# A graph network with a routed FFN on one core: a half unit of GpSimd moved, one-hots dealt anew, TensorE's and the routing's order changed

### Which function is being tuned?

```python
feat = concat([n_f[edge_src], n_f[edge_dst]], axis=1)          # n_f = layernorm(x)
e_f  = concat([relu(feat[:128] @ W_hh + b), relu(feat[128:768] @ W_oo + b), relu(feat[768:] @ W_ho + b)])
logit = (e_f @ W_a + b_a)[:, 0]
m   = segment_max(logit, edge_dst)                             # maximum of each destination
ex  = exp(logit - m[edge_dst])
den = segment_sum(ex, edge_dst);  alpha = ex / den[edge_dst]
z_f = segment_sum(alpha[:, None] * n_f[edge_src], edge_dst)
x   = x + concat([relu(concat([n_f, z_f], 1)[:64] @ W_hn + b), relu(...[64:] @ W_on + b)])
h = layernorm(x) @ hasher_w.T;  sim = h @ keys.T               # 256 keys
vals, idx = top_k(sim, 4);  w = softmax(vals)
for k in range(4):                                             # each key has its own 1024x32 and 32x1024
    out += w[k] * (silu(x_n @ values_down[idx[k]]) @ values_up[idx[k]])
x = x + out * scale
```

### Which lines change?

Six edits in the order of the file. (1) `ACT_WINDOWS` falls from 64 to 56, and ScalarE makes 32, 16 and 8 windows around its two halves of unit 15 (before 24, 20 and 20). (2) GpSimd makes three `head_src`, waits for the end of VectorE's split of the maxima (`segrows_ready`), makes the half unit, and then the other three. (3) L1165 and L1166 become one instruction, which gives the negative difference, and exp takes it with scale -1. (4) VectorE's order within the pairs changes a little. (5) VectorE makes the second half of the first down subtraction ahead of its wait for `sim`; the routing is made for the first 16 columns, and for the other 240 after the split of group 0's turned values; loop index 1 is written out ahead of the loop. (6) TensorE's products of units 12 and 13 are dealt in single chunks around the chain's steps, and the turn of group 0 stands ahead of chunk 4 of the second down product.

```diff
-ACT_WINDOWS = 64
+ACT_WINDOWS = 56
...
@@ gpsimd
             nc.gpsimd.memset(ones[:], 1.0).then_inc(pool_chain, 1)
-            for i in range(HEAD):
+            def head_source(i):
                 nc.gpsimd.tensor_scalar(head_src[:, i, :], iota16[:], idx_col[:, 0, i:i + 1], None,
                                         ALU.is_equal).then_inc(headsrc_ready, 1)
+            for i in range(3):
+                head_source(i)
             pool.wait_ge(hi_ready[0], 15)
+            pool.wait_ge(segrows_ready, 1)
             nc.gpsimd.tensor_tensor(half(wlo, 0, 0), half(raw, 0, 0), half(whi, 0, 0).bitcast(F32), ALU.subtract)\
                 .then_inc(lo_ready[0], 1)
+            for i in range(3, HEAD):
+                head_source(i)
@@ scalar
-            nc.scalar.activation(ex[:], peak[:], ACT.Exp).then_inc(ex_ready, 1)
+            nc.scalar.activation(ex[:], peak[:], ACT.Exp, scale=-1.0).then_inc(ex_ready, 1)
...
-            window_destinations(0, 24)
+            window_destinations(0, 32)
             hi(1, 7, parts=(0,))
-            window_destinations(24, 44)
+            window_destinations(32, 48)
             hi(1, 7, parts=(1,))
-            window_destinations(44, ACT_WINDOWS)
+            window_destinations(48, ACT_WINDOWS)
@@ vector
-            link(nc.vector.tensor_scalar(peak[:], peak[:], ba_b[:, 0:1], None, ALU.add))
-            nc.vector.tensor_tensor(peak[:], logit[:], peak[:], ALU.subtract).then_inc(diff_ready, 1)
+            nc.vector.scalar_tensor_tensor(out=peak[:], in0=peak[:], scalar=ba_b[:, 0:1], in1=logit[:],
+                                           op0=ALU.add, op1=ALU.subtract).then_inc(diff_ready, 1)
...
             head_destination(1)
+            window_destinations(1)
+            head_destination(2)
             dve.wait_ge(lo_ready[0], 15)
             lo(0, 7, parts=(1,))
-            window_destinations(1)
-            head_destination(2)
             head_destination(3)
             window_destinations(2)
             head_destination(4)
+            window_destinations(3)
             lo(1, 7, parts=(0,))
-            window_destinations(3)
             window_destinations(4)
...
             nc.vector.tensor_copy(hT_sb[:], bank(1)[0:2 * PD, 0:N]).then_inc(hT_copied, 1)
+            lo(1, SLOT_W, down=True, parts=(1,))
             dve.wait_ge(sim_done, 1)
...
             last.then_inc(top_ready, 1)
-            lo(1, SLOT_W, down=True, parts=(1,))
             dve.wait_ge(top_ready, 1)
...
-                link(nc.vector.tensor_scalar(route[:, t, :], iota[:], topf[:, t, 0:1], tope[:, t, 0:1],
-                                             ALU.is_equal, ALU.mult))
...
+            def routes(cols):
+                for t in range(NT):
+                    link(nc.vector.tensor_scalar(route[:, t, cols], iota[:, cols], topf[:, t, 0:1], tope[:, t, 0:1],
                                                  ALU.is_equal, ALU.mult))
+                    for k in range(1, TOPK):
+                        link(nc.vector.tensor_scalar(rtmp[:, t, cols], iota[:, cols], topf[:, t, k:k + 1],
+                                                     tope[:, t, k:k + 1], ALU.is_equal, ALU.mult))
+                        link(nc.vector.tensor_tensor(route[:, t, cols], route[:, t, cols], rtmp[:, t, cols], ALU.add))
...
+            routes(slice(0, GX))
             weigh(0)
-            lo(0, SLOT_W + 1)
-            with dve.Fori(1, NG - 1) as g:
+            lo(0, SLOT_W + 1, parts=(0,))
+            gT_lo_part(0)
+            lo(0, SLOT_W + 1, parts=(1,))
+            routes(slice(GX, XP))
+            weigh(1)
+            lo(1, SLOT_W + 1, down=True)
+            lo(0, SLOT_W + 2)
+            with dve.Fori(2, NG - 1) as g:
@@ tensor
+            def both_slice(first_bank, aT, at, u, k, start=False, stop=False):
...
             both_parts(0, nT, 0, 12, start=True, parts=(0,))
             node_bias(0, 3, NH, start=False)
+            both_slice(0, nT, 0, 12, 2)
             pe.wait_ge(seg_done, COLS)
...
             last.then_inc(seg_turned, 1)
-            both_parts(0, nT, 0, 12, parts=(1,))
+            both_slice(0, nT, 0, 12, 3).then_inc(used[0], 1)
...
                              start=True, stop=True).then_inc(seg_spread, 1)
+            both_slice(0, nT, 0, 13, 0)
             pe.wait_ge(segrows_ready, 1)
...
             last.then_inc(blocks_peaked, 1)
-            both_parts(0, nT, 0, 13)
+            both_slice(0, nT, 0, 13, 1).then_inc(used[1], 1)
+            both_parts(0, nT, 0, 13, parts=(1,))
...
-                    if within and c == C - 2:
+                    if within and c == C // 2:
                         within()
```

More of the change, by code:

```diff
@@ L1274, in _ @@
                 link(nc.vector.tensor_scalar(tope[:, t, 0:TOPK], tope[:, t, 0:TOPK], tsum[:, t, 1:2], None, ALU.mult))
-                link(nc.vector.tensor_scalar(route[:, t, :], iota[:], topf[:, t, 0:1], tope[:, t, 0:1],
-                                             ALU.is_equal, ALU.mult))
-                for k in range(1, TOPK):
-                    link(nc.vector.tensor_scalar(rtmp[:, t, :], iota[:], topf[:, t, k:k + 1], tope[:, t, k:k + 1],
+            def routes(cols):
+                for t in range(NT):
+                    link(nc.vector.tensor_scalar(route[:, t, cols], iota[:, cols], topf[:, t, 0:1], tope[:, t, 0:1],
                                                  ALU.is_equal, ALU.mult))
-                    link(nc.vector.tensor_tensor(route[:, t, :], route[:, t, :], rtmp[:, t, :], ALU.add))
+                    for k in range(1, TOPK):
+                        link(nc.vector.tensor_scalar(rtmp[:, t, cols], iota[:, cols], topf[:, t, k:k + 1],
+                                                     tope[:, t, k:k + 1], ALU.is_equal, ALU.mult))
+                        link(nc.vector.tensor_tensor(route[:, t, cols], route[:, t, cols], rtmp[:, t, cols], ALU.add))
             def weigh(g):
@@ L1580, in unit_ready @@
                 pe.wait_ge(lo_ready[u % 2], 2 * (u // 2) + j + 1)
+            def both_slice(first_bank, aT, at, u, k, start=False, stop=False):
+                s, c = u % 2, 4 * (u % 2) + k
+                if k % 2 == 0:
+                    unit_ready(u, k // 2)
+                for g in range(2):
+                    for n, w in enumerate((w_hi, w_lo)):
+                        last = nc.tensor.matmul(bank(first_bank + g), aT[:, c, at:at + P],
+                                                w[s][:, c % 4, g * HALF:(g + 1) * HALF],
+                                                start=start and c == 4 * s and n == 0,
+                                                stop=stop and c == C - 1 and n == 1)
+                return last
             def both_parts(first_bank, aT, at, u, start=False, stop=False, parts=(0, 1), consume=True):
@@ L1585, in both_parts @@
                 for j in parts:
[L1586 to L1593, removed]
+                    for k in (2 * j, 2 * j + 1):
+                        last = both_slice(first_bank, aT, at, u, k, start, stop)
                     if consume:
```

### What does the profiler show before the change?

The page is one execution under the profiler, slowest core; times in us unless marked ns, Lnnn a source line. Parts: engine busy times, 40 slices in busy tenths (PEclk is TensorE's granted clock), DMA queues, the critical chain, the costliest instruction groups (busy, mean ns, idle before and its releaser), DMA issues.

```text
span 737.5 us, 9610 instructions
## 1 busy us (share of the span) xinstructions
PE 699.4 (95%) x3313; PEld 550.0 (75%) x3313; DVE 503.0 (68%) x697; ACT 383.7 (52%) x502; POOL 226.7 (31%) x334
## 2 busy tenths in 40 slices
PE   3999998998989899999998999999999999999998
PEld 3877776786655556587877888888888888888886
DVE  5898689399999999758887435645346554456453
ACT  3753989676755554738454433543324534345440
POOL 3292668799876885600500000000000000000000
PEclk9999999999999999999999999999999999999999
DMA  8785321422000005508555366444664535654411
GB/s 315 278 337 185 159 103 69 172 114 115 2 1 1 0 2 192 219 1 310 172 202 204 140 227 216 135 184 148 227 227 156 180 145 202 227 188 153 178 50 58
DMA packets 50059, 114.22 MB, mean 155 GB/s; under 512 B 2245, under 2 KB 35397, under 8 KB 44906
## 3 DMA queue, kind: packets, MB, share of 16 engines
q1 hardware_dynamic: 49418, 112.95, 41.9%
q0 software_dynamic: 160, 0.66, 0.2%
q10 hardware_dynamic: 448, 0.20, 0.1%
HBM read 112.74 MB, written 1.05 MB: 154 GB/s over the span
## 4 chain that ended last, share of the span: by engine, by line
PE 62%; POOL 14%; DVE 9%; ACT 7%; issue 5%; DMA 1%; DVEq 0%; SPq 0%; ACTq 0%; POOLq 0%
PE ps L1354 18%; PE ps L1356 17%; PE ps L1355 17%; POOL peak L547 5%; POOL pen L552 4%; POOL oh_src L549 4%; PE ps L1324 3%; DVE wlo L841 2%; ACT oh_dst L754 2%; PE ps L1590 2%; ACT chunk_col L663 2%; ACT whi L605 2%; ACT chunk_gap L658 1%; POOL wlo L558 1%; PE ps L1345 1%
## 5 line engine op out<-in xcount | busy, mean ns | idle before, releaser
L841 DVE TENSOR_TENSOR wlo<-raw,whi 128x2048 fp32r<-128x2048 f32 x99 | 224.4, 2290 | 63.3 <-ACT whi L605 62.5
L605 ACT ACTIVATE whi<-raw 128x2048 fp32r<-128x2048 f32 x104 | 196.0, 1912 | 85.8 <-PE ps L1356 64.7
L1354 PE MATMUL ps<-whi,nT 128*128 128x512 f32 x392 | 157.0, 400 | 0.2 <-ACT act_g L797 0.2
L1356 PE MATMUL ps<-wlo,nT 128*128 128x512 f32 x392 | 152.9, 390 | 0.0
L1355 PE MATMUL ps<-whi,nT 128*128 128x512 f32 x392 | 152.9, 390 | 0.0
L1033 DVE SCALAR_TENSOR_TENSOR ps<-ps,xt 128x1024 f32<-128x1024 f32 x80 | 97.3, 1227 | 2.3 <-PE ps L1380 1.3
L1354 PE MATMUL ps<-whi,gT_hi 128*128 128x512 f32 x240 | 93.5, 390 | 1.8 <-issue 1.8
L1356 PE MATMUL ps<-wlo,gT_hi 128*128 128x512 f32 x240 | 93.5, 389 | 0.0
L1355 PE MATMUL ps<-whi,gT_lo 128*128 128x512 f32 x240 | 93.4, 389 | 0.0
L1288 DVE TENSOR_TENSOR gw<-act_g,route 128x512 f32<-128x512 f32 x32 | 20.7, 689 | 105.1 <-ACT act_g L805 105.1
L1354 PEld LDWEIGHTS ps<-whi,nT 128*128 128x128 f32 x392 | 73.6, 188 | 18.5 <-issue 3.6
(11 more groups left out here) (270 smaller groups left out, 940.8 us busy)
## 6 DMA issues: line engine op xcount, KB each, us to landing
raw<-n_L_ffn_values_down_dram SPq DMA_DIRECT2D x16, 2048.0 KB, 8.1
raw<-in_L_ffn_values_up_dram SPq DMA_DIRECT2D x16, 2048.0 KB, 7.4
raw<-in_L_gnn_W_hh_dram SPq DMA_DIRECT2D x8, 1024.0 KB, 8.8
raw<-in_L_gnn_W_oo_dram SPq DMA_DIRECT2D x8, 1024.0 KB, 6.0
raw<-in_L_gnn_W_ho_dram SPq DMA_DIRECT2D x8, 1024.0 KB, 4.7
raw<-in_L_gnn_W_hn_dram SPq DMA_DIRECT2D x8, 1024.0 KB, 4.7
raw<-in_L_gnn_W_on_dram SPq DMA_DIRECT2D x8, 1024.0 KB, 4.8
xt<-in_x_dram SPq DMA_DIRECT2D x4, 512.0 KB, 7.3
```

The source lines that it names most:

```text
L605: nc.scalar.activation(half(whi, s, j, down), half(raw, s, j, down), ACT.Copy)\
L841: nc.vector.tensor_tensor(half(wlo, s, j, down), half(raw, s, j, down), half(whi, s, j, down).bitcast(F32), ALU.subtract)\
L1354: nc.tensor.matmul(o, a_hi, b_hi, start=start, stop=False)
L1356: return nc.tensor.matmul(o, a_hi, b_lo, start=False, stop=stop)
```

### What were the times without the change?

| | us |
|---|---|
| median of the timed runs | 741.45 |
| the profiled execution | 739.22 |
| its span | 737.5 |
| TensorE busy | 699.4 (95%) |
| VectorE busy | 503.0 (68%) |
| ScalarE busy | 383.7 (52%) |
| GpSimd busy | 226.7 (31%) |
| loop of the experts, from about | 380 to the end |

### What did the forecast say?

TensorE was taken to bound the kernel, so only its waits pay: -1.9 us at the pairs and -2.1 at the loop's entry sum to -4.0, 741.45 to 737.4 us, range 736.2 to 739.7.

### Did it help?

Run time went down by 0.56%.

The kernel after takes 736.82 us (median of 6 runs, 736.08 to 739.39), the kernel before 741.45 beside it: ratio 0.9944, 95% interval 0.9929 to 0.996, or 4.15 us less (3.0 to 5.3). The ratio is that of the means, 737.30 and 741.42; the medians lie 4.6 apart. 737.4 was forecast.

What follows compares the result with a forecast made beforehand.

Steps and rivals of the forecast that it cites:

- two gains: Pairs' last four groups begin earlier, -1.9 us (bounds -1.05 and -2.6); loop's entry earlier, -2.1 (bounds -0.7 and -2.35).
- Half unit and merged instruction: Maxima's chain: half unit starts earlier, merged instruction waits for its end; gain 2.0 us if blocked, 2.6 if free.
- two rows in doubt: Profile rows disagreeing on GpSimd contention: `pen` took 2.47 us under two-input L841; two-input L1186 took 1.22 with `nf` begun.
- Cast: Behind the exponentials: cast L1168 meets a `head_src`; 0.15 us counted, at worst 0.93.
- TensorE's order: Products moved around the maxima's chain: chain loses 0 to 0.3 us, 0.05 taken; clock's fall may vanish, counted 0.
- Deal: One-hots in the pairs: window number 56 ready at the same sum as before, so nothing gained at windows 48 to 55.
- rival 4: Pairs: TensorE's idle time grows to some 3 us, clock falls and stays at 0.50, costing 8 us; 745.4, chance 0.04.
- Rival 1: Front lost through `head_src` waits or a clock fall ahead of windows 48 to 55, loop's entry kept; 739.2, chance 0.11.
- Entry: Loop's entry: narrow routing and earlier turn let `up(0)` start at 391.7 instead of 393.83; -2.1 us.
- delay of `silu`: Ahead of the routing: VectorE's moved lower half makes ScalarE's `silu` L797, and TensorE behind it, 0.21 us later.
- Rival 2: Loop's entry: 14 narrow routing instructions cost 0.47 instead of 0.25, TensorE waits 1.4 us for `gw`; 738.8, chance 0.08.
- The other 240 columns: Routing queued behind the weight unit's second half: 6.2 us, 390.8 to 397.0, costing nothing with 3 us to spare.

Runs made afterwards that it cites:

- e8: Kernel before with only the two instructions L1165 and L1166 merged, GpSimd's half unit left in place; one run, 739.82 us beside 740.62 for the kernel before.
- e2: Kernel before with only GpSimd's half unit moved and the two instructions merged; 0.9984 of the kernel before (0.997 to 0.9998), -1.2 us.
- e4: Kernel before with only TensorE's products of units 12 and 13 dealt around the chain of the maxima; 0.9995 of the kernel before (0.9982 to 1.0008).
- e9: Changed kernel with TensorE's products of units 12 and 13 back in their old order; 0.9934 of the kernel before (0.9917 to 0.9951).
- e3: Kernel before with only the one-hots dealt anew (56 windows on ScalarE in 32, 16, 8; VectorE's order as changed); 1.0013 of the kernel before (1.0 to 1.0025).
- e7: Changed kernel run again, nothing edited; 0.9937 of the kernel before (0.9921 to 0.9952).
- e11: Changed kernel run once more, nothing edited; 0.9945 of the kernel before (0.993 to 0.996).
- e6: Changed kernel with ScalarE's last windows ahead of its last half unit (32, half, 24, half); 0.9928 of the kernel before (0.9915 to 0.994), median 735.11 us.
- e10: Changed kernel with ScalarE's last windows ahead of its last half unit, run again; 0.9913 of the kernel before (0.9898 to 0.9928), median 734.18 us.

### Why was the prediction right?

The forecast's two gains are the two that came, each with the mechanism named. Step by step:

- *Half unit and merged instruction.* Held to the half unit's end, as taken: 2.0 of the bounds 2.0 and 2.6, and it measured 2.15. Of the two rows in doubt e8 bears out the first for a half unit: 80 columns with two SBUF inputs took 2.69 us beside GpSimd's two-input subtraction and 0.71 where it began 0.6 before that ended. The Trainium skill ("SBUF — State Buffer", "Who interferes with whom") says so for a VectorE instruction with two SBUF inputs; both runs agree. L1161 and its like, with one input in PSUM, took 0.84 beside the half unit, as they did before. L1165, with one tensor and a column of `b_a`, was held as long (2.64), so that it takes two inputs is not shown; nor does a run explain why L1186 took just 1.22 beside `nf`.
- *Cast.* 0.15 was counted for a `head_src` beside it; it took 0.22 against 0.20. With that the front came to 2.14 at the first one-hot instead of 1.85, and e2 shows 2.1 at the end of the pairs.
- *TensorE's order: 0.* e4 and e9 show 0 within their errors. The fall at 285 to 288 us stands in 4 of 6 profiles with the old order (not in e3 and e9) and in none of 7 with the new: it went away and paid nothing.
- *Deal: worth nothing at windows 48 to 55.* Right in its sum (307.00 instead of a forecast 306.6, with 0.72 of that from ahead of the mark; e3 29.59 after T against 29.61). What I missed is that TensorE comes to these windows sooner, and so waits longer at one place: 0.79 ahead of windows 40 to 47 became 1.66 ahead of 48 to 55. I had it as rival 4's "some 3 us" with 8 us behind it, at 4 in 100. I also read 308.49 in the kernel before as a wait for ScalarE. No wait stands there: TensorE had three products of its own from 307.60 to 308.56. The groups of windows 40 to 47 and 48 to 55 begin 1.97 apart, as do those of 48 to 55 and 56 to 63 in e7 and e11, where ScalarE had finished its windows by then. So in the kernel before the rows do not tell ScalarE's limit from TensorE's own pace.
- *Rival 4.* Its sign, the granted clock of 0.50 after 300 us, did come, in 3 of 5 profiles with this deal (after, e3, e9) and in none of 8 where the wait was shorter or gone. But it ended within the pairs or soon behind them, between 311.7 and 316 us: last pairs 34.89, against 33.23 and 33.10 of the same kernel without it, so 1.7 us and not 8; in e9, by 33.78, 0.6. It never turned the sign. Rival 1 named the same fall and priced it as the front lost: so it was in the first profile, where 0.48 of 2.21 was left, but not in e7 and e11. That a fall lasts some 3.5 us was in the profile, and I used it against the rival; in the kernel after this one lasted 6.8.
- *Entry.* 2.6 from the second down product to `up(0)`, where the forecast had 2.31, and 2.1 with the delay of `silu` taken off. The delay was half of the 0.21: TensorE's wait there went from 0.20 to 0.29. The other 0.3 is the turn and the products behind it: the turn came 4.89 behind the second down product (forecast 5.0) and `up(0)` 6.36 behind the turn (forecast 6.5), both without a wait. The narrow routing took 14 instructions in 3.9 us (380.28 to 384.19), 0.28 each against 0.25, which cost nothing since TensorE had until 386.3. Rival 2 falls with it. The other 240 columns and `weigh(1)` were waited for by nobody.
- *The sum.* 4.0 forecast, 4.15 measured (4.7 and 4.1 in the repeats). The parts alone add to 2.1 + 1.2 - 1.0 + 0.4 = 2.7; each has an error of about 1, so a sum of 4 is not excluded, but whether the parts help one another is open. By the traces both terms were forecast too small: 2.2 instead of 1.9 at windows 48 to 55, and 2.6 instead of 2.1 at the entry, together 4.8. That the time came within 0.2 of the forecast is partly luck; the interval allows 3.0 to 5.3.
- *What a single profile hid.* The execution of before was 2.23 under its median, and I carried that difference over unchanged. Its clock fell nowhere ahead of the mark (see the last section), and TensorE's products waited under 0.1 for the weight unit at 344.75, but 0.4 to 2.5 for the same unit in all twelve other profiles (1.2 in after, 2.5 in e7). "Elsewhere TensorE runs without a gap worth naming" passed over that wait, where the weight load stood for 0.51. Read alone, the two profiles show a third of the gain.

Open stays what decides whether the clock falls behind a wait of 1.66 us: the same wait, in the same kernel, was followed by a fall once and by none twice.

### What carries over to other kernels?

When a chain instruction of 80 columns takes 2.6 us, look for what ran on GpSimd until its very end; moving that work under instructions that read PSUM was worth 1.9 of a wait of 2.4 here, and merging two instructions only the cheap one. When several consumers wait for one producer, put side work behind the last item that is wanted at once, not between (one moved line: 0.7 us in e6, not clear of the noise, and 2.4 in e10). And compare places in a trace from a shared mark near them, with more than one execution, before a small difference of two spans is believed.

### What was not expected of the hardware?

The program alone does not set where the granted clock falls to its lower level (0.50): it fell at 75, 150, 175, 221 and 245 us in some executions and not in others, although the edits touch nothing ahead of 278 us, and behind the same 1.66 us wait in some executions of the changed kernel. Its price in the pairs was 0.6 to 1.7 us. Ahead of the mark it depended on the place. T is 278.6 to 278.9 in the seven profiles without a fall at 75, 150 or 175 us, 279.6 in the one with a fall at 75 alone, and 280.0 to 280.6 in the five with one at 150 or 175. The falls between 220 and 250 us left T where it was.
